# Latent attention with a column of ones in the values, and the values of a group one tile later

### What is the reference?

```python
def _L2_xattn_ref(Q, K, Wq_d, W_qk, Wkv_d, Wv_u):
    B, N, NKV = (2, 256, 256)
    ...
    H = 16
    HD = E // H
    LQ = E // 8
    LKV = E // 16
    ...
    C_q = Q @ Wq_d
    C_kv = K @ Wkv_d
    CqWqk = (C_q @ W_qk).reshape(b, n, H, LKV)
    scores = jnp.einsum('bnhl,bkl->bhnk', CqWqk, C_kv) / jnp.sqrt(jnp.asarray(LKV, dtype=Q.dtype))
    attn = jax.nn.softmax(scores, axis=-1)
    V_up = (C_kv @ Wv_u).reshape(b, nkv, H, HD)
    out = jnp.einsum('bhnk,bkhd->bnhd', attn, V_up)
    return out.reshape(b, n, H * HD)

x = x + jnp.tanh(g_xattn[2]) * _L2_xattn_ref(_layernorm(x, axis=-1), ctx_4096, ...)
```

### Which lines change?

Vu gets a column of ones between the high and the low half of each head's values, so that the product with the high half of the probabilities is 65 columns wide and that with the low half 33; column 32 of the result is the row sum. ScalarE's exponential has no accumulation. TensorE makes the values in steps 2 and 3. In step 4 VectorE inverts the sums out of PSUM and scales the values with the gate and the inverse in one instruction; GpSimd's multiplication by the gate is gone and its additions move to step 4. GpSimd sets the column of ones once, before the stage.

```diff
@@ -352,6 +352,7 @@
         E1, R1 = 8, 16
 
         HD2, LQ2 = 32, 64
+        VW = 2 * HD2 + 2
         wqd = r.take("wqd", [P, NC, LQ2], F32)
         wqk = r.take("wqk", [P, D], F32)
         wvu = r.take("wvu", [P, D], F32)
@@ -364,14 +365,12 @@
         cqT = r.pair("cqT", [P, NT * P])
         AT_place = Region(r.at)
         AT = r.pair("AT", [P, 4, NT * P])
-        Vu = r.take("Vu", [P, NX, 16, 2 * HD2], F16)
-        assert r.at <= w16T_at
-        r = Region(w16T_at)
+        Vu = r.take("Vu", [P, NX, 16, VW], F16)
+        r = Region(max(r.at, w16T_at))
         low_src = r.take("low_src", [P, 4, D], F32)
         wkvd = r.take("wkvd", [P, NC, HD2], F32)
         wkvdP = r.pair("wkvdP", [P, NC, P])
         quant = r.take("quant", [P, 6], F32)
-        sums = r.take("sums", [P, 16], F32)
         ginv = r.take("ginv", [P, 2, 4], F32)
         assert r.at <= 212544
         low_more = small1.rearrange("p a d -> p (a d)")
@@ -382,7 +381,7 @@
         magnitude = [base1.rearrange("p c d -> p (c d)"), AT_place.take("magnitude", [P, 2048], F32)]
         S2 = AttentionSems(sem, A2.name)
         S2.prob = base1
-        part = xn[:, 0, :].rearrange("p (r n) -> p r n", r=2)
+        part = xn[:, 0:2, :]
         PT2 = Region(after_ctx + 2 * 32768 + 16384).pair("PT2", [P, 2, A2.chunks, W4])
 
         FF = 2048
@@ -1045,28 +1044,29 @@
                 pe.wait_ge(a2_lo, 5 + max(1, k))
             if isinstance(i, int) and i == 0 and k == 15:
                 pe_absolute(pe, 0)
+                pe.wait_ge(vu_split, 16)
             return three(pe, PS[:, bank, :], [x[:, i, g * P:(g + 1) * P] for x in AT],
                          [x[:, h, b * SK:(b + 1) * SK] for x in Ck], True, True)
 
         def low_rank_values(pe, j, g, step):
 
-            if step > 2:
+            if step not in (2, 3):
                 return
             b = g // 2
-            if step == 1:
-                if isinstance(j, int) and j == 0 and g % 2 == 0:
-                    pe.wait_ge(vu_split, 8 + 4 * g)
+            if step == 2:
+                if isinstance(j, int) and j == 0 and g == 0:
+                    pe.wait_ge(vu_split, 8)
                 pe.wait_ge(S2.probs_hi, 16 * j + HG * g + HG)
                 pe.wait_ge(S2.probs_lo, 16 * j + HG * g + HG)
                 if not (isinstance(j, int) and j == 0 and g == 0):
                     pe.wait_ge(x_mid, 4 * j + g)
-            for h in (2 * step - 2, 2 * step - 1):
-                for x, width in ((0, 2 * HD2), (1, HD2)):
+            for h in (2 * step - 4, 2 * step - 3):
+                for x, width in ((0, 2 * HD2 + 1), (1, HD2 + 1)):
                     for c in range(A2.chunks):
-                        last = pe.matmul(PS[:, BANK_O, h * 64:h * 64 + width], PT2[x][:, g % 2, c, h * P:(h + 1) * P],
+                        last = pe.matmul(PS[:, BANK_O, h * VW:h * VW + width], PT2[x][:, g % 2, c, h * P:(h + 1) * P],
                                          Vu[:, b * A2.chunks + c, 4 * j + h, 0:width],
                                          start=x == 0 and c == 0, stop=x == 1 and c == A2.chunks - 1)
-            if step == 2:
+            if step == 3:
                 last.then_inc(S2.valued, 1)
 
         def pe_down(pe, t):
@@ -1325,9 +1325,12 @@
                     bank = scores_bank(a, k)
                     dst = s.prob[:, prob_ring(a, k), :]
                     src = dst if a is A0 else PSflat[:, bank * 512:bank * 512 + a.keys]
-                    sum_ = sums[:, k:k + 1] if a is A2 else total[:, k % 4:k % 4 + 1]
-                    act.activation(dst, src, ACT.Exp, bias=peak[:, k % 4:k % 4 + 1], scale=scale,
-                                   accum_out=sum_).then_inc(s.exped, 1)
+                    bias = peak[:, k % 4:k % 4 + 1]
+                    if a is A2:
+                        act.activation(dst, src, ACT.Exp, bias=bias, scale=scale).then_inc(s.exped, 1)
+                    else:
+                        act.activation(dst, src, ACT.Exp, bias=bias, scale=scale,
+                                       accum_out=total[:, k % 4:k % 4 + 1]).then_inc(s.exped, 1)
                 elif item and a is A3:
                     act.wait_ge(m.s.un_mm, NT * (i + 1) + item[2] + 1)
                     act_squares(act, BANK_U, item[2] % 2, m.s.un_sq)
@@ -1608,17 +1611,13 @@
         def pool_scaled(pool, s, j, g, step):
 
             count = 4 * j + g + 1
-            if step == 2:
-                pool.wait_ge(s.summed, count)
-                pool.tensor_tensor(ginv[:, g % 2, :], inv, gate[:, 2:3].to_broadcast([P, HG]), ALU.mult)\
-                    .then_inc(s.normed, 1)
-            if step == 3:
+            if step == 4:
                 x = X[:, g, bass.ds(j * P, P)].rearrange("p (h d) -> p h d", h=HG)
-                y = part[:, g % 2, :].rearrange("p (h d) -> p h d", h=HG)
+                y = part[:, g % 2, 0:HG * VW].rearrange("p (h d) -> p h d", h=HG)
                 pool.wait_ge(x_mid, count)
-                pool.tensor_tensor(x, x, y[:, :, 0:32], ALU.add).then_inc(s.scaled, 1)
+                pool.tensor_tensor(x, x, y[:, :, 0:HD2], ALU.add).then_inc(s.scaled, 1)
                 pool.wait_ge(s.scaled, count)
-                pool.tensor_tensor(x, x, y[:, :, 32:64], ALU.add).then_inc(x_done, 1)
+                pool.tensor_tensor(x, x, y[:, :, HD2 + 1:VW - 1], ALU.add).then_inc(x_done, 1)
 
         def pool_latent(pool, s):
             def slot(i, n, first, units, tail):
@@ -1676,7 +1675,7 @@
 
         def pool_low_value(pool, t):
 
-            hi, lo = Vu[:, t, :, 0:HD2], Vu[:, t, :, HD2:2 * HD2]
+            hi, lo = Vu[:, t, :, 0:HD2], Vu[:, t, :, HD2 + 1:VW - 1]
             v = low_slots[t].rearrange("p (h d) -> p h d", d=HD2)
             pool.wait_ge(low_copied, 2 + t + 1)
             pool.tensor_scalar(hi, v, onesm[:, 0:1], 1.0, ALU.mult, ALU.mult).then_inc(vu_split, 1)
@@ -1722,6 +1721,7 @@
             pool_low_weights(pool)
             pool_weight(pool, 8)
             pool_bias(pool)
+            pool.memset(Vu[:, :, :, HD2:HD2 + 1], 1.0)
             for t in range(2):
                 pool_low_value(pool, t)
             pool_norm(pool, 4)
@@ -1978,18 +1978,17 @@
                     if step == 3 and m is not None:
                         dve.wait_ge(s.o_hi, 4 * j + g + 1)
                         dve.tensor_tensor(m.O[1], heads(PS[:, BANK_O, :]), m.O[0], ALU.subtract).then_inc(s.o_lo, 1)
-                    if step == 1 and m is None:
-                        dve.wait_ge(s.exped, 16 * j + HG * g + HG)
-                        dve.reciprocal(inv, sums[:, HG * g:HG * g + HG]).then_inc(s.summed, 1)
-                    if step == 3 and m is None:
+                    if step == 4 and m is None:
                         dve.wait_ge(s.valued, 4 * j + g + 1)
                         if not (isinstance(j, int) and j == 0 and g < 2):
                             dve.wait_ge(x_done, XD[3] + 4 * j + g - 1)
-                        o = PS[:, BANK_O, 0:HG * 64].rearrange("p (h d) -> p h d", h=HG)
+                        o = PS[:, BANK_O, 0:HG * VW].rearrange("p (h d) -> p h d", h=HG)
+                        dve.reciprocal(ginv[:, g % 2, :], o[:, :, HD2]).then_inc(s.normed, 1)
                         dve.wait_ge(s.normed, 4 * j + g + 1)
-                        dve.tensor_tensor(part[:, g % 2, :].rearrange("p (h d) -> p h d", h=HG), o,
-                                          ginv[:, g % 2, :].unsqueeze(2).to_broadcast([P, HG, 64]), ALU.mult)\
-                            .then_inc(x_mid, 1)
+                        dve.scalar_tensor_tensor(out=part[:, g % 2, 0:HG * VW].rearrange("p (h d) -> p h d", h=HG)
+                                                 [:, :, 0:VW - 1], in0=o[:, :, 0:VW - 1], scalar=gate[:, 2:3],
+                                                 in1=ginv[:, g % 2, :].unsqueeze(2).to_broadcast([P, HG, VW - 1]),
+                                                 op0=ALU.mult, op1=ALU.mult).then_inc(x_mid, 1)
                     if step == 5 and m is not None:
                         dve.wait_ge(s.projected, 4 * j + g + 1)
                         dve.scalar_tensor_tensor(out=X[:, g, :], in0=PS[:, BANK_Y, :], scalar=gate[:, gcol:gcol + 1],
```

### What does the profiler show before the change?

The page is one execution under the profiler, slowest core; times in us unless marked ns, Lnnn a source line. Parts: engine busy times, 40 slices in busy tenths (PEclk is TensorE's granted clock), DMA queues, the critical chain, the costliest instruction groups (busy, mean ns, idle before and its releaser), DMA issues.

```text
span 1425.4 us, 22656 instructions
## 1 busy us (share of the span) xinstructions
PE 1303.2 (91%) x7052; PEld 672.7 (47%) x7052; DVE 1044.3 (73%) x1984; ACT 704.3 (49%) x1715; POOL 725.2 (51%) x742
## 2 busy tenths in 40 slices
PE   6997999999999866888799999979999999999988
PEld 3553444444444334356554454535555445445454
DVE  5556798888989786688866343378887877887864
ACT  4223444454444344687686443455555545555432
POOL 2334676676765555533343331256656665755540
PEclk9999999999999978699999999999999999999999
DMA  7000766756565623000004000055776675675740
GB/s 282 30 30 21 149 136 160 152 136 155 133 161 126 147 108 119 1 1 0 1 1 148 30 30 1 0 117 135 160 168 138 155 175 133 151 171 122 176 100 30
DMA packets 380178, 149.36 MB, mean 105 GB/s; under 512 B 352281, under 2 KB 353945, under 8 KB 379602
## 3 DMA queue, kind: packets, MB, share of 16 engines
q1 hardware_dynamic: 378626, 147.96, 42.9%
q10 hardware_dynamic: 1488, 0.59, 0.2%
HBM read 63.58 MB, written 1.05 MB: 45 GB/s over the span
## 4 chain that ended last, share of the span: by engine, by line
PE 72%; DVE 12%; issue 7%; ACT 4%; POOL 4%; DMA 2%; SPq 0%; DVEq 0%; ACTq 0%; POOLq 0%
PE PS L678 14%; PE PS L679 14%; PE PS L680 14%; PE PS L899 10%; PE PS L914 7%; DVE arena L1963 3%; PE PS L920 3%; DVE arena L1947 2%; PE PS L863 2%; PE PS L731 1%; POOL arena L1584 1%; PE PS L1066 1%; PE PS L851 1%; DMA arena<-x_wv 1%; PE PS L954 1%
## 5 line engine op out<-in xcount | busy, mean ns | idle before, releaser
L678 PE MATMUL PS<-arena 128*128 128x512 f16 (+5 forms) x1164 | 428.5, 370 | 27.4 <-ACT arena L1329 7.9
L679 PE MATMUL PS<-arena 128*128 128x512 f16 (+5 forms) x1164 | 428.8, 370 | 0.0
L680 PE MATMUL PS<-arena 128*128 128x512 f16 (+5 forms) x1164 | 428.0, 369 | 0.0
L1584 POOL TENSOR_SCALAR arena<-arena 128x512 f16<-128x512 f32 (+1 forms) x256 | 279.0, 1090 | 172.6 <-DVE arena L1956 169.4
L1963 DVE SCALAR_TENSOR_TENSOR arena<-arena 128x512 f16<-128x512 f32 (+1 forms) x256 | 272.8, 1066 | 13.8 <-POOL arena L1584 13.0
L1507 POOL TENSOR_TENSOR arena<-arena 128x512 f16<-128x512 f32 (+5 forms) x176 | 213.8, 1226 | 86.2 <-ACT arena L1222 36.6
L1329 ACT ACTIVATE arena<-PS,arena 128x768 f32<-128x768 f32 (+1 forms) x192 | 159.1, 828 | 168.1 <-DVE arena L1947 104.0
L899 PE MATMUL PS<-arena 128*128 128x512 f16 x960 | 237.0, 379 | 2.9 <-DMA arena<-arena 2.9
L1947 DVE TENSOR_REDUCE arena<-PS 128x1 f32<-128x768 f32 (+1 forms) x192 | 165.1, 860 | 46.5 <-PE PS L680 45.6
L678 PEld LDWEIGHTS PS<-arena 128*128 128x128 f16 (+2 forms) x1164 | 116.3, 100 | 160.4 <-issue 27.4
L680 PEld LDWEIGHTS PS<-arena 128*128 128x128 f16 (+2 forms) x1164 | 116.1, 100 | 124.3 <-issue 7.6
(11 more groups left out here) (202 smaller groups left out, 1744.6 us busy)
## 6 DMA issues: line engine op xcount, KB each, us to landing
arena<-x_wq SPq DMA_DIRECT2D x16, 1024.0 KB, 6.1
arena<-x_wo SPq DMA_DIRECT2D x16, 1024.0 KB, 6.3
arena<-arena SPq DMA_TRANSPOSE x256, 3.2
arena<-f_down SPq DMA_DIRECT2D x1, 4096.0 KB, 13.9
arena<-f_up SPq DMA_DIRECT2D x1, 4096.0 KB, 14.0
arena<-ctx SPq DMA_DIRECT2D x2, 1024.0 KB, 12.0
arena<-x_wk SPq DMA_DIRECT2D x2, 1024.0 KB, 9.7
arena<-x_wv SPq DMA_DIRECT2D x2, 1024.0 KB, 14.9
```

The source lines that it names most:

```text
L678: pe.matmul(ps, lh, rh, start=first, stop=False)
L679: pe.matmul(ps, lh, rl, start=False, stop=False)
L680: return pe.matmul(ps, ll, rh, start=False, stop=last)
L1584: pool.tensor_scalar(m.split[:, h, 0, :], s.prob[:, prob_ring(a, k), :], inv[:, k % 4:k % 4 + 1], 1.0, ALU.mult, ALU.mult).then_inc(s.prob ...
```

### What were the times without the change?

| | |
|---|---|
| time, median of 3 | 1429.86 us |
| profiled execution, its own time | 1427.24 us |
| its span | 1425.4 us |
| mean granted TensorE clock | 0.968 |
| TensorE busy | 1303.2 us, 91% |
| VectorE busy | 1044.3 us, 73% |
| ScalarE busy | 704.3 us, 49% |
| GpSimd busy | 725.2 us, 51% |
| latent attention | first exponential at 605.2 us, last values product starts at 710.0 us |

### What was expected?

It took TensorE's 1.02 us stall per group as what ends last, with TensorE and VectorE nearly full: 8.7 us saved over fifteen groups, less 0.3 at the end, 8.4 off 1429.86; predicted 1421.5 us, between 1416.5 and 1427.5.

### What happened to the run time?

The edit saved 0.6% of the run time.

The changed kernel takes 1421.32 us (median of five, 1420.31 to 1422.69) where the kernel before takes 1429.86 us (1429.11 to 1430.12). The ratio is 0.994, with a 95% interval from 0.9928 to 0.9952: 8.5 us less by the medians, 6.9 to 10.3 us by the interval. The profiled executions have spans of 1425.4 and 1419.5 us, 5.9 us apart. In them latent attention, from its first exponential to the first transposition of the next stage, went from 107.16 us (604.65 to 711.81) to 99.88 us (605.35 to 705.23): 7.3 us less. (The 605.2 us given for the kernel before is the start of the first accumulator read; the exponential itself starts at 604.65.)

The account below looks back on a forecast made before the run.

Parts of the forecast that it names:

- this stand as what ends last: Latent attention, once a group: TensorE waits 1.02 us at the values for VectorE's fourth-tile low half; asking later removes it.
- not all of the 1.02 us comes back: Latent attention groups: of the 1.02 us stall only 0.58 us is saved, 6.18 us becoming 5.6 us.
- a floor of 5.3 us for both engines: Latent attention: TensorE and VectorE need 5.3 us a group by busy time, which limits the saving.
- the chain through VectorE and ScalarE: Within a group: copy, low half, next maximum, next exponential run through both engines and leave slack only in part; no size.
- distance from the limit: ScalarE loses its accumulator read, 197 ns a tile, 0.79 us a group, taking it further from the limit.
- its strongest way to the other side: VectorE's reciprocal and scaling delay maximum and exponentials; groups add some 0.25 us, kernel 1433.5 us; slower by over 0.2%: 0.06.
- some 0.2 us: VectorE's order in a group: the reciprocal directly ahead of the 414 ns scaling adds some 0.2 us.
- fifteen steady groups at 0.58 us, 8.7 us: Latent attention: 0.58 us saved in each of fifteen steady groups, 8.7 us in all.
- less 0.3 us: End of latent attention: the reciprocal now follows the last values, costing 0.3 us and leaving 8.4 us saved.

### Why was the prediction right, and where its sum was not?

The whole came out as forecast, 1421.3 us for 1421.5, and the mechanism was the one that was named. But two terms of the sum were mis-sized in opposite ways, and in the traces latent attention, the stage that was changed, lost 7.3 us and not 8.4; that the time was met to 0.2 us is partly luck.

What gained the time is the later place of the values. Before, once in each group of four tiles, TensorE stood 0.8 to 1 us ahead of the values products until VectorE's low half of the fourth tile's probabilities was there. With that order changed alone, and all of ScalarE's accumulation kept, the kernel took 1419.97 us, a ratio of 0.9923 to before, and a group went from 6.18 to 5.57 us. The prediction named this stand as what ends last, and that step holds. So does its step that not all of the 1.02 us comes back: 0.5 us did. Its reason, a floor of 5.3 us for both engines, was read from busy times, and these are no floor: in the kernel before one usual group shows TensorE busy for 5.36 us (684.36 to 690.54), in the changed kernel for 5.63 us (678.88 to 684.56) with all but the same products. What held the group at 5.68 us is the other thing that the prediction named, the chain through VectorE and ScalarE.

ScalarE's accumulator read is a side effect. The prediction counted it as distance from the limit and gave it no time. The later values alone kept every read and gained the most. With the column of ones alone, in the old order, the read was gone and the kernel was slower, 1432.45 us, ratio 1.0018. With the read put back into the changed kernel a group grew by 0.18 us; the whole took 1427.06 us, 4 to 5 us more than the change by the ratios, of which the stage shows 2.0. So the read costs nothing that shows while TensorE stands and 0.18 us a group when it doesn't: twice in a group VectorE waits for a copy of ScalarE that the read delays by 0.09 us.

The column of ones costs what the prediction gave as its strongest way to the other side, a serial pair on VectorE. It puts the reciprocal ahead of the scaling that depends on it, 0.61 us of VectorE where the scaling alone had taken 0.33, ahead of the next maximum and of the next low half. The prediction had put some 0.2 us on it; these are 0.28, and alone it lengthened the group by 0.30 us. The runs give each step of a group as the difference of two kernels: 6.18, less 0.61 for the later values, plus 0.29 for the column of ones with its serial pair and wider products (the changed kernel with its accumulation, 5.86, against the later values alone, 5.57), less 0.18 for the read, is the measured 5.68 us. The forecast was 5.6.

The first mis-sized term is "fifteen steady groups at 0.58 us, 8.7 us". Not every group was 6.18 us long: of the thirteen between the first and the fourteenth scaling, four took 7.07 to 7.14 us, every second one in the loop over the middle bodies. These lost 0.90 us each on average, the nine others 0.50. In such a group the first sixteen values products take 1.2 us instead of 0.59, in both kernels. Before, that delay added to the stand; after, three of the four long groups are only 0.3 to 0.4 us longer than the usual ones, the first one 1.1 us. Up to the start of the last low half the stage lost 9.8 us (103.76 to 93.94), not 8.7.

The second is the end, "less 0.3 us". From the start of the last low half to the next stage it grew from 3.40 to 5.94 us, by 2.5. The later step moved the last scaling behind 1.88 us of statistics in VectorE's order, so that its reciprocal began 1.2 us after the values were done, and let the values wait for the scaling of the group ahead. Another 0.46 us went to TensorE's clock, which fell to half ahead of the last values. With the statistics moved behind, the end was 4.31 us. The prediction had looked at the dependence of the last group alone and not at the order in which VectorE would come to it.

Together the stage lost 7.3 us where 8.4 were forecast. The whole time lost 8.5 us by the medians, 6.9 to 10.3 by the interval, and the two profiled spans 5.9. The stage in the traces agrees with the interval. Outside the stage one difference shows: TensorE's half granted clock at its end lasted 10.2 us in the changed kernel (700 to 711 us) and 6.8 us before (710 to 717 us), added up from the granted clock of each microsecond. Whether that is the whole of the 1.4 us by which the spans gained less than the stage was not shown.

After the change VectorE sets the pace, with a small part of ScalarE in it. From start to start its ten instructions fill 5.41 of the 5.68 us of a usual group, and the two gaps of 0.13 us end with a copy of ScalarE. Doing the scaling twice, 0.40 us of VectorE more, lengthened the group by 0.39 us (1430.8 us for the whole). TensorE's busy time of 19.90 of 20 us doesn't say that it is the limit: the weight loads of its transpositions wait for the low halves, 11.2 us in 605 to 700 us.

The two halves of the change are therefore one gain and one loss. By the trace the later values alone had the shorter stage, 97.17 against 99.88 us; the whole times, 0.9923 and 0.994, point the same way with intervals that overlap.

### What carries over to other kernels?

When an engine that is nearly full stands once a period for a result made just before, ask first whether it has other work to do ahead of that wait: here one slot later gave 0.61 us of a group of 6.18 back without a faster producer. Before moving work from an engine with slack to one that is full, see what it puts in series there: here 0.18 us a group saved on ScalarE cost 0.29 us through VectorE. Where a step moves later, follow it to the last pass too, and look at what else of the same engine's order it now falls behind.

### What did the runs show of the hardware?

- In these traces, of two VectorE instructions in a row that don't need each other, the second starts before the first's time is over: a 0.17 us reciprocal delays the next maximum by 0.09 us, a 0.69 us low half the next one by 0.61. Where the second needs the first, the reciprocal takes 0.21 us ahead of the scaling.
- The scaling as one instruction with two multiplications takes 489 ns for 260 columns out of PSUM; the single multiplication took 414 ns for 256. The Trainium skill, "VectorE: DVE Perf Modes", section "The TRN2 errata — SBUF-src ops pay a fixed extra latency per instruction", gives (N + 151) / 0.96 ns for an fp32 `tensor_tensor` and 691 ns measured at 512 columns; by it an estimate for 256 columns is 424 ns. The traces come within 10 ns of both, though they read PSUM: 414 ns for the single multiplication, 688 ns for the low half of 512 columns, which writes fp16.
- ScalarE's accumulator read shows as 192 to 197 ns, but begins 0.59 us into the 0.69 us exponential. The copy behind it starts 0.09 us later with the read than without. Its cost in the changed kernel was 0.18 us for the four tiles of a group, not 0.79.
- Sixteen values products with addresses from registers took 1.19 to 1.28 us at the start of every second group in the loop and mostly 0.59 us otherwise; the trace has 64 register operations of 46 ns on that line. That these cause it was not tried.
- At the end of the stage TensorE's granted clock fell from full to half, from 2.4 to 1.2 GHz, in the trace of every kernel here, but not at the same point. In the changed kernel it fell while TensorE stood for 2.12 us ahead of the last values; 32 values products took 1.49 us there. It stayed at 0.50 past the first transpositions of the next stage (705.23), until 710 us:

```profile
698.00:701.00 3.00, 0.88 (x16) 0.67 (x13) 1.96 (x4) 0.94 (x2) 0.32 (x1) 0.90 0.00 0
701.00:703.00 2.00, 1.24 (x31) 1.13 (x28) 1.34 (x3) 0.00 (x0) 0.55 (x2) 0.50 0.02 4
...
705.00:707.00 2.00, 1.77 (x8) 1.57 (x8) 1.25 (x6) 0.62 (x1) 0.57 (x2) 0.50 0.03 8
```

With the statistics behind, TensorE stood the same 2.12 us, and the same 32 products ran at full clock in 1.03 us:

```profile
703.00:705.00 2.00, 1.03 (x32) 0.96 (x32) 0.75 (x3) 0.00 (x0) 0.86 (x2) 1.00 0.01 4
705.00:707.00 2.00, 0.66 (x3) 0.66 (x4) 2.00 (x5) 0.00 (x0) 0.87 (x2) 0.81 0.00 0
```

The Trainium skill, "TensorE: Matmul & The Clock Gate", section "What's actually happening", says: "the default state is throttled, and activity releases the throttle." The trace of the changed kernel agrees: the clock fell in a stand and came back (0.59 in 709 to 711 us, 1.00 in 711 to 713) while the transpositions ran almost without a gap (busy 2.00 of 2 us in 707 to 709).
